# Attention context moved to feature rows by transfers, in a two-FFN, one-retention block

## The chip, the cores and the metric

One core of one Trainium2 chip runs the whole block in one launch. The metric is the device time of that launch in microseconds, the median of several runs.
## The reference

For `x` of 4 batches, 1024 tokens, 128 features:

```
x = x + 0.5 * ffn(layernorm(x))
x = x + retention(layernorm(x))
x = x + 0.5 * ffn(layernorm(x))

ffn(x):  h = layernorm(x) * g1 + b1;  q, k, v = h Wq, h Wk, h Wv      # 16 heads of 8
         x = x + (softmax(q k^T / sqrt(8)) v) Wo
         m = layernorm(x) * g2 + b2
         p = softmax(m Wg); the two largest of 8 experts, weights normed to sum 1
         return x + sum over the two of weight * (gelu(m W1[e] + b1[e]) W2[e] + b2[e])
```

The retention is causal, linear and decayed by 0.96875 a token. The attention part of the two `ffn` calls ("layers" below) is where the change is.

## The kernel before, in words

**Tiling.** The 64 heads (4 batches of 16) are worked in 16 groups of four heads, group `g` belonging to batch `g // 4`. A group has 16 steps `s`. Steps 0 to 7 belong to the first half of the 1024 queries, 8 to 15 to the second; in each step the four heads' scores for 512 queries against 128 keys are computed.

**A step.** PE computes scores with keys on partitions (`score`, L1564), ScalarE takes the exponential of each 128x512 piece (L837) into `pbuf`, and PE multiplies it with the values, two steps later (`weigh`, L1593), into one PSUM bank that holds, for each head, 8 rows of context and one row of softmax denominators (the values carry a column of ones). Scores live in a ring of three PSUM banks. So that the exponentials stay in range, each query's maximum is found ahead, one group earlier: PE computes the scores again with queries on partitions (`top`, L1578) into two pairs of banks used in turn (the "maxima's ring"), and VectorE reduces each 128x1024 pair to its maxima (L1012). GpSimd splits the negated maxima in three bf16 parts (`split_max`), SP turns them by a transposing transfer, stores them to DRAM and loads them as three more rows of the query stack `qs` (`stack_max`, L409 to L423), so that the score matmul subtracts them. `load_stacks` (L393) loads the query and key stacks of a group, 24 transfers.

**Context before.** When a half's eight steps are done, ScalarE copies the accumulator bank to `ct` (`keep_context`, L814). PE turns it with four transposes into a slot of the maxima's ring (`turn_context`), and VectorE takes the reciprocals of the denominators from there (L997) and multiplies (L1000) into `cx`, tokens on partitions. It does so in step 4 for the group before's second half and in step 12 for the present group's first half. Once a batch is complete, PE turns `cx` back to features on partitions (job "cx", L1515), ScalarE copies it to `cxt` (L776), and PE multiplies by Wo (job "wo", L1519).

**The order around it.** Every engine's order is written out by loops over `g` and `s`. Jobs of a finished batch are put between the steps of the next groups by `asides(g)`: of batch b, chunk 2b in group 4b+4 and chunk 2b+1 in group 4b+5 (a chunk is 512 tokens): "cx" in step 0, "wo" in step 2, later "zt" and "lg" for the gate. GpSimd adds the residual (`residual`, L556) and norms; VectorE takes its statistics in step 6. PE works the jobs in order: a job that waits holds up everything behind it. `LATE` has those of the last batch, which run beside the expert stage (`mix`). `clear_rows` clears a DRAM scratch with 52 transfers from SP in layer 0, eight parts spread over groups -1 to 6. SP's order in a group is: stacks of group g+2, second maxima of g, first maxima of g+1, clears.

Of the kernel before, what the change touches and what calls it, by code (L numbers as in the profile page):

```python
# [89 lines left out]
def asides(g):  # L90
# [7 lines left out]
    if b is not None and gi < 2:  # L98
        put(0, "cx", 2 * b + gi)
        put(2, "wo", 2 * b + gi)  # L100
# [26 lines left out]
LAST = CHUNKS - 1  # L127
LATE = (("wo", LAST - 1), ("cx", LAST), ("wo", LAST), ("zt", LAST - 1), ("lg", LAST - 1), ("zt", LAST),
# [26 lines left out]
def max_slots():  # L155

    order = []
    for layer in range(2):
        for g in range(-1, GROUPS):
            for s in range(16):  # L160
                if g + 1 < GROUPS:
                    order += [(layer, "m", g + 1, s, 0), (layer, "m", g + 1, s, 1)]
                if s == 4 and g >= 1:
                    order.append((layer, "ctx", g - 1, 1))
# [52 lines left out]
def macaron(nc, x_in, small_in, w, out):  # L217
    with ExitStack() as ctx:  # L218
# [9 lines left out]
        cx = qkv[:, 0:TILES * D]  # L228
# [17 lines left out]
        cxt, mtf = ([sb(f"{n}{i}", [P, 512])[:, :] for i in range(2)] for n in ("cxt", "mtf"))  # L246
# [22 lines left out]
        with ExitStack() as phase:  # L269
# [14 lines left out]
            rden = at_("rden", [P, 2, 16])  # L284
        with ExitStack() as phase:
# [29 lines left out]
        part_dram = nc.dram_tensor("part_scratch", [2, BATCH, 2, 3, P, SEQ], BF16, kind="Internal").ap()  # L315
        nm_dram = nc.dram_tensor("nm_scratch", [2, 48, P], BF16, kind="Internal").ap()
# [16 lines left out]
        pv_done, ct_ready = sem("pv_done"), sem("ct_ready")  # L333
        split_done = [sem("k_split"), sem("q_split")]
# [43 lines left out]
        def _(sp):  # L378
# [45 lines left out]

            def attend(layer):
# [80 lines left out]
        def _(pool):  # L506
# [28 lines left out]
            def split_max(layer, g, half):  # L535
# [11 lines left out]
                pool.tensor_tensor(col[:, 2], r, col[:, 1], ALU.subtract).then_inc(nm_ready, 1)  # L547

# [129 lines left out]
            def attend(layer):  # L678
# [60 lines left out]
        def _(act):  # L739
# [15 lines left out]
            def aside(layer, job):  # L755
# [19 lines left out]
                elif what == "cx":  # L775
                    act.activation(cxt[job[1] % 2], bank, ACT.Copy).then_inc(s_taken, 1)  # L776
# [64 lines left out]
            def late_aside(layer, job):  # L841
# [5 lines left out]
                if what == "cx":  # L847
                    ins = act.activation(cxt[job[1] % 2], bank, ACT.Copy)
# [97 lines left out]
        def _(dve):  # L946
# [44 lines left out]
            def context(layer, g, half):  # L991
# [6 lines left out]
                tile = (g // 4) * KT + 4 * half  # L998
                dst = cx[:, tile * D:(tile + 4) * D].rearrange("p (t n) -> p t n", t=4)
                dve.tensor_tensor(dst[:, :, g % 4 * 32:g % 4 * 32 + 32].rearrange("p t (h n) -> p t h n", h=GH),  # L1000
                                  src[:, :, :, 0:DH], rd.unsqueeze(3).broadcast_to([P, 4, GH, DH]),
                                  ALU.mult).then_inc(max_taken, 1)

# [463 lines left out]
        def _(pe):  # L1467
# [7 lines left out]

            def s_slot(*key):
# [13 lines left out]
            def aside(layer, job):  # L1490
# [20 lines left out]
                elif what == "cx":  # L1511
                    c = job[1]
                    pe.wait_ge(max_taken, M_SLOT[layer, "ctx", 4 * (c // 2) + 3, c % 2] + 1)
# [340 lines left out]
```

## Time and profile before

| | us |
|---|---|
| median of 3 runs | 1913.16 (1912.44 to 1913.28) |
| the profiled execution's own time | 1914.12 |
| its span, first to last instruction | 1912.2 |
| DVE busy | 1501.3 (79%) |
| ACT busy | 1397.7 (73%) |
| PE busy (matmuls overlap, ends modelled) | 1720.7 (90%) |
| POOL busy | 643.3 (34%) |

The shares are means over stages with different limits: attention of layer 0, its expert stage, the retention, and the same two stages again. The two attention stages last about 650 us each (VectorE's maximum reductions run from 46.7 to 700.1 us in layer 0, from 1038.9 to 1685 in layer 1). What the change is worth is to be read there, from what a group of heads costs each engine and from what ends the waits at its edges.

### The profile page before, as it was taken

To read this page: it belongs to the slowest core of one execution; us is meant where nothing else is said; L and a number is where in the kernel's file an instruction comes from. 1 tells how busy PE (TensorE), PEld (TensorE's weight loads), DVE (VectorE), ACT (ScalarE), POOL (GpSimd) and SP (SyncE) were. 2 spreads that over 40 slices of the span, in tenths; PEclk is the share of its full clock that TensorE was granted. 3 is DMA by queue.
4 is the path that set the end of the run, shared out by engine and by line. 5 is a ranking of instruction groups with operands and counts; after the bars stand their busy time and mean duration, and the time that the engine had idled before them with its cause. 6 is when DMAs were issued, how large, how long until landed. Compare 5 with 4: busy or idle time off the path is not lost. (4 is left out here: it accounts for less than half of the span.)

```text
span 1912.2 us, 41418 instructions
## 1 busy us (share of the span) xinstructions
PE 1720.7 (90%) x15628; PEld 754.9 (39%) x15628; DVE 1501.3 (79%) x2306; ACT 1397.7 (73%) x2709; POOL 643.3 (34%) x1036
## 2 busy tenths in 40 slices
PE   3879999999999998998496799999999999998994
PEld 2322223223223235898273222232223223237894
DVE  4979999999999973544555999999999999935544
ACT  4479998998898986443234589988998998894441
POOL 4700033153243332575014600141333153243663
PEclk9889999999999999999696999999999999999997
DMA  3332232210010003675203200100100110024676
GB/s 118 129 135 77 84 116 96 99 44 20 22 43 27 15 18 122 199 247 167 88 1 99 86 22 20 37 22 20 37 28 21 34 47 20 5 88 134 217 244 200
DMA packets 93204, 155.15 MB, mean 81 GB/s; under 512 B 29712, under 2 KB 56848, under 8 KB 93008
## 3 DMA queue, kind: packets, MB, share of 16 engines
q1 hardware_dynamic: 83920, 133.78, 22.1%
q0 software_dynamic: 9088, 18.76, 2.8%
q8 instruction: 123, 2.02, 0.4%
q14 instruction: 73, 0.60, 0.1%
HBM read 93.93 MB, written 56.44 MB: 79 GB/s over the span
## 5 line engine op out<-in xcount | busy, mean ns | idle before, releaser
L1012 DVE TENSOR_REDUCE nmax<-ps 128x2 f32<-128x1024 f32 x1024 | 1180.9, 1215 | 91.5 <-PE ps L1578 89.1
L837 ACT ACTIVATE pbuf<-ps 128x512 f32<-128x512 f32 x2048 | 1106.4, 597 | 132.9 <-PE ps L1564 111.6
L1593 PE MATMUL ps<-pbuf,vst 128*32 128x256 f32 x8192 | 655.1, 392 | 19.8 <-ACT ct L814 19.8
L1578 PE MATMUL ps<-ks,qs 48*128 48x512 bf16 x2048 | 398.6, 387 | 28.6 <-DVE nmax L1012 19.6
L1564 PE MATMUL ps<-qs,ks 51*128 51x512 bf16 x2048 | 410.1, 389 | 12.7 <-DMA qs<-nm_scratch 12.1
L1593 PEld LDWEIGHTS ps<-pbuf,vst 128*32 128x32 f32 x8192 | 163.8, 108 | 398.7 <-issue 228.2
L1564 PEld LDWEIGHTS ps<-qs,ks 51*128 51x128 bf16 x2048 | 103.9, 93 | 422.1 <-ACT pbuf L837 354.2
L544 POOL CAST nm<-negm 128x16 bf16<-128x16 f32 x64 | 13.0, 203 | 718.5 <-DVE negm L1020 718.5
L886 ACT ACTIVATE mh<-ps,wt 128x256 f32<-128x256 f32 x312 | 126.1, 470 | 144.5 <-PE ps L1702 144.5
L674 POOL DMA_INDIRECT y_scratch<-ysb,goes x156 | 151.2, 969 | 86.0 <-DVE ysb L1365 50.7
L1702 PE MATMUL ps<-mx,wt 128*128 128x256 f32 x624 | 151.8, 387 | 3.1 <-DVE mx L1347 3.1
L1714 PE MATMUL ps<-wt,mh 128*128 128x128 f32 x1248 | 152.8, 276 | 0.0
L1714 PEld LDWEIGHTS ps<-wt,mh 128*128 128x128 f32 x1248 | 146.7, 193 | 0.1
L645 POOL DMA_INDIRECT rows_scratch<-zn,idx x128 | 124.5, 972 | 54.9 <-issue 50.8
L1578 PEld LDWEIGHTS ps<-ks,qs 48*128 48x128 bf16 x2048 | 100.9, 95 | 100.4 <-DVE nmax L1012 70.9
L1702 PEld LDWEIGHTS ps<-mx,wt 128*128 128x128 f32 x624 | 114.6, 194 | 16.6 <-DVE mx L1347 3.9
L1353 DVE TENSOR_TENSOR my<-ps,wt 128x256 f32<-128x256 f32 x78 | 33.1, 424 | 89.6 <-PE ps L1714 89.5
L1347 DVE TENSOR_SCALAR mx<-ps,small 128x256 f32<-128x256 f32 x78 | 42.4, 543 | 59.2 <-PE ps L1694 59.2
L997 DVE RECIPROCAL rden<-ps 128x16 f32<-128x16 f32 x64 | 15.9, 248 | 57.2 <-PE ps L1473 57.2
L1473 PE MATMUL ps<-small,qkv 128*128 128x128 f32 x128 | 23.9, 317 | 40.1 <-ACT qkv L751 36.5
L770 ACT ACTIVATE qkv<-ps 128x512 f32<-128x512 f32 x32 | 19.1, 596 | 50.3 <-PE ps L1502 30.7
L1502 PE MATMUL ps<-ah,small 128*128 128x512 f32 x64 | 45.2, 819 | 4.0 <-ACT ah L762 4.0
(236 smaller groups left out, 1225.6 us busy)
## 6 DMA issues: line engine op xcount, KB each, us to landing
wt<-in_w SPq DMA_DIRECT2D x78, 578.0 KB, 3.9
rows_scratch<-wt SPq DMA_DIRECT2D x52, 417.5 KB, 4.4
part_scratch<-qkv SPq DMA_DIRECT2D x32, 384.0 KB, 2.6
ks<-part_scratch SPq DMA_DIRECT2D x384, 32.0 KB
qs<-part_scratch SPq DMA_DIRECT2D x384, 32.0 KB
xt<-rows_scratch SPq DMA_DIRECT2D x78, 130.0 KB
qkv<-y_scratch SPq DMA_DIRECT2D x16, 512.0 KB, 7.1
y_scratch<-ysb,goes POOLq DMA_INDIRECT x156
```

The lines of the kernel that those rows point to most:

```text
L645: pool.indirect_dma_start(rows_dram, bass.IndirectOffsetOnAxis(ap=idx[:, b * KT + t, k:k + 1], axis=0), zn2[:, b % 2, k, t, :], None).then ...
L674: pool.indirect_dma_start(y_dram, bass.IndirectOffsetOnAxis(ap=goes[n % NY][:, h:h + 1], axis=0), ysb[n % NY][:, h, :], None).then_inc(y_s ...
L837: act.activation(pbuf[:, step % 3, u, :], ps[:, s_bank(i), :], ACT.Exp, scale=SCALE).then_inc(s_taken, 1)
L886: act.activation(mh[n % 2][:, f, :], ps[:, 2 + 2 * (n % 2) + f // 2, f % 2 * SLOTS:f % 2 * SLOTS + SLOTS], ACT.Gelu_apprx_tanh, bias=wt[n ...
L1012: dve.tensor_reduce(nmax[:, half, kh, 4 * j + 2 * u:4 * j + 2 * u + 2], ps[:, bank:bank + 2, :], AX.X, ALU.max, negate=True).then_inc(max_ ...
L1347: dve.tensor_scalar(mx[n % 2][:, :], ps[:, 2 + 2 * (n % 2), 0:SLOTS], cols[:, 2:3], cols[:, 3:4], ALU.mult, ALU.add).then_inc(mx_ready, 1)
L1502: mm(ps[:, bank, :], wqkv_sb[:, first:first + D], ah[c % 2], start=True, stop=True).then_inc(s_filled, 1)
L1564: mm(ps[:, bank, :], ks[G % 3][rows, u // 2, s % 8 * P:(s % 8 + 1) * P], qs[G % 3][rows, u // 2, s // 8 * 512:s // 8 * 512 + 512], start=True,
L1578: last = mm(ps[:, bank + hb, :], qs[G % 3][rows, pair, first:first + P], ks[G % 3][rows, pair, kh * 512:kh * 512 + 512], start=True, stop= ...
L1593: last = mm(ps[32 * u:32 * u + 32, PV_BANK, cut], vst[G % 2][:, s % 8, u, :], pbuf[:, (G * 16 + s) % 3, u, cut], start=(s % 8 == 0 and par ...
L1702: last = mm(ps[:, 2 + 2 * (n % 2) + f // 2, f % 2 * SLOTS:f % 2 * SLOTS + SLOTS], wt[n % NWT][:, f * P:(f + 1) * P], mx[n % 2][:, :], star ...
L1714: last = mm(ps[:, 6 + n % 2, h * D:(h + 1) * D], mh[n % 2][:, f, h * P:(h + 1) * P], wt[n % NWT][:, FF + f * P:FF + (f + 1) * P], start=(f ...
```

## The change

1. `send_heads`: SP no longer leaves `ct` to PE but sends it. One transfer puts the four denominator rows in a DRAM scratch, and four put the heads' 8 rows each to their 8 feature partitions of `heads_in`, which lies where `cx` lay. ScalarE's next copy to `ct` now waits for these five.
2. The denominators of a chunk's four groups are loaded as 128 partitions of 64 (`den`), VectorE takes one reciprocal of them (`shares`), and `send_shares` writes them to DRAM and loads them with eight transfers, one for each feature of a head, beside the heads. GpSimd multiplies (`share`), and Wo waits for that (`heads_ready`). This is placed at the groups in `SHARED_AT`: 4, 8, 12 for batches 0 to 2, and 15 for the first three groups of batch 3 (`far_groups`).
3. Only the last group's context still goes by TensorE and VectorE, and its features are turned with `turn_heads` to partitions 96 to 127.
4. In SP's queue the second maxima of a group stand ahead of the stack loads. The clears begin with group 0 and end with group 5.

The core of the diff:

```diff
     if b is not None and gi < 2:
-        put(0, "cx", 2 * b + gi)
-        put(2, "wo", 2 * b + gi)
+        put(3, "wo", 2 * b + gi)
...
+SHARED_AT = {min(4 * b + 4, GROUPS - 1): 2 * b for b in range(BATCH)}
...
+def far_groups(c):
+
+    return (min(4 * (c // 2) + 4, GROUPS - 1) - 4 * (c // 2))
...
+            def send_heads(layer, g, half):
...
+                sp.wait_ge(ct_ready, 2 * (layer * GROUPS + g) + half + 1)
...
+                sp.dma_start(den_dram[half, gi * GH:(gi + 1) * GH, :], ct[DH::32, :]).then_inc(den_written, 16)
+                for h in range(GH):
+                    to = slice(gi * 32 + h * DH, gi * 32 + (h + 1) * DH)
+                    sp.dma_start(heads_in[to, c % 4, 0, :], ct[32 * h:32 * h + DH, :]).then_inc(heads_sent[half], 16)
+                if gi == far_groups(c) - 1:
+                    far = far_groups(c) * 32
+                    sp.wait_ge(den_written, 16 * (2 * (layer * (GROUPS - 1) + g) + half + 1))
+                    sp.dma_start(den[0:far, half, :], den_dram[half].rearrange("h (a n) -> (h a) n", a=8)[0:far, :]
+                                 ).then_inc(den_landed, 16)
+
+            def send_shares(layer, c):
...
+                sp.wait_ge(share_ready, n + 1)
...
+                sp.dma_start(share_dram[half].rearrange("h (a n) -> (h a) n", a=8)[0:far, :],
+                             den[0:far, half, :]).then_inc(share_written, 16)
+                sp.wait_ge(share_written, 16 * (n + 1))
+                for d in range(DH):
+                    sp.dma_start(heads_in[d:far:DH, c % 4, 1, :], share_dram[half, 0:far // DH, :]
+                                 ).then_inc(share_landed, 16)
...
                 for g in range(-1, GROUPS):
+                    if g in SHARED_AT:
+                        send_shares(layer, SHARED_AT[g])
+                    if g >= 0:
+                        stack_max(layer, g, 1)
+                    if g >= 1:
+                        send_heads(layer, g - 1, 1)
                     if g + 2 < GROUPS:
                         load_stacks(layer, g + 2)
-                    if g >= 0:
-                        stack_max(layer, g, 1)
...
                     if g + 1 < GROUPS:
                         stack_max(layer, g + 1, 0)
+                    if g in SHARED_AT:
+                        send_shares(layer, SHARED_AT[g] + 1)
+                    if 0 <= g < GROUPS - 1:
+                        send_heads(layer, g, 0)
...
-                    if layer == 0 and g < 7:
-                        clear_rows(range(CLEARS * (g + 1) // 8, CLEARS * (g + 2) // 8))
+                    if layer == 0 and 0 <= g < 6:
+                        clear_rows(range(CLEARS * g // 6, CLEARS * (g + 1) // 6))
...
+            def share(layer, c):
+
+                far = far_groups(c) * 32
+                pool.wait_ge(heads_sent[c % 2],
+                             16 * GH * (layer * (GROUPS - 1) + 4 * (c // 2) + far_groups(c)))
+                pool.wait_ge(share_landed, 16 * DH * (layer * CHUNKS + c + 1))
+                pool.tensor_tensor(heads_in[0:far, c % 4, 0, :], heads_in[0:far, c % 4, 0, :],
+                                   heads_in[0:far, c % 4, 1, :], ALU.mult).then_inc(heads_ready, 1)
...
                     if g >= 0:
                         split_max(layer, g, 1)
+                    if g in SHARED_AT:
+                        share(layer, SHARED_AT[g])
...
                         scatter(layer, b, range(KT // 2, KT))
+                    if g in SHARED_AT:
+                        share(layer, SHARED_AT[g] + 1)
...
                 act.wait_ge(pv_done, 16 * G + 8 * half + 8)
+                sent = layer * (GROUPS - 1) + g
+                if half and g < GROUPS - 1:
+                    act.wait_ge(heads_sent[0], 16 * GH * (sent + 1))
+                    act.wait_ge(den_written, 16 * (2 * sent + 1))
+                elif g and not half:
+                    act.wait_ge(heads_sent[1], 16 * GH * sent)
+                    act.wait_ge(den_written, 16 * 2 * sent)
                 act.activation(ct[:, :], ps[:, PV_BANK, :], ACT.Copy).then_inc(ct_ready, 1)
...
+            def shares(layer, c):
+
+                far = far_groups(c) * 32
+                dve.wait_ge(den_landed, 16 * (layer * CHUNKS + c + 1))
+                dve.reciprocal(den[0:far, c % 2, :], den[0:far, c % 2, :]).then_inc(share_ready, 1)
...
-                        if s == 4 and g >= 1:
-                            context(layer, g - 1, 1)
-                        if s == 12 and g >= 0:
+                        if s == 15 and g + 1 in SHARED_AT:
+                            shares(layer, SHARED_AT[g + 1])
+                        if s == 9 and g in SHARED_AT:
+                            shares(layer, SHARED_AT[g] + 1)
+                        if s == 12 and g == GROUPS - 1:
                             context(layer, g, 0)
...
                 elif what == "wo":
-                    pe.wait_ge(s_taken, S_SLOT[layer, "cx", job[1]] + 1)
+                    pe.wait_ge(heads_ready, layer * CHUNKS + job[1] + 1)
...
-                        if s == 4 and g >= 1:
-                            turn_context(layer, g - 1, 1)
-                        if s == 12 and g >= 0:
+                        if s == 12 and g == GROUPS - 1:
                             turn_context(layer, g, 0)
```

**SP at the start of layer 0.** From the part writes of chunks 6 and 7 (`part_scratch`) on. `ks2` and `qs2` are the stacks of group 2, `nmt` and `nm_scratch` the maxima on their way, `wt0` the zeros of the clears. Before:

```order
L390 DMA part_scratch<-qkv 128x3x512 x4
L450 DMA rows_scratch<-wt0 128x835 x6
L407 DMA ks2<-part_scratch 8x2x1024 x12
L407 DMA qs2<-part_scratch 8x2x1024 x12
L413 DMA_TRANSPOSE nmt<-nm 128x1x128
L417 DMA nm_scratch<-nmt 48x128
L422 DMA qs0<-nm_scratch 3x2x512 x2
```

And in the changed kernel:

```order
L400 DMA part_scratch<-qkv 128x3x512 x4
L423 DMA_TRANSPOSE nmt<-nm 128x1x128
L427 DMA nm_scratch<-nmt 48x128
L432 DMA qs0<-nm_scratch 3x2x512 x2
L417 DMA ks2<-part_scratch 8x2x1024 x12
L417 DMA qs2<-part_scratch 8x2x1024 x12
L423 DMA_TRANSPOSE nmt<-nm 128x1x128
L427 DMA nm_scratch<-nmt 48x128
L432 DMA qs1<-nm_scratch 3x2x512 x2
L446 DMA den_scratch<-ct 4x512
L449 DMA qkv<-ct 8x512 x4
L504 DMA rows_scratch<-wt0 128x835 x8
```

The maxima of group 0 pass 24 loads, and six clears leave this place. Behind the first maxima of group 1 the first sends appear, and eight clears behind them.

**VectorE around the start of group 4**, where batch 0 is complete. `nmax` are the maximum reductions, and `negm` joins a half's maxima, one reduction into step 0 or step 8. Before, from step 12 of group 3 to step 6 of group 4:

```order
L997 RECIPROCAL rden<-ps 128x16
L1000 TENSOR_TENSOR qkv<-ps,rden 128x4x32
L1012 TENSOR_REDUCE nmax<-ps 128x2 x7
L1020 TENSOR_TENSOR negm<-nmax 128x16
L1012 TENSOR_REDUCE nmax<-ps 128x2 x9
L997 RECIPROCAL rden<-ps 128x16
L1000 TENSOR_TENSOR qkv<-ps,rden 128x4x32
L1012 TENSOR_REDUCE nmax<-ps 128x2 x4
L1131 BN_STATS st<-x 128x6 x4
```

In the changed kernel, from step 8 of group 3 to step 6 of group 4, `den` being the gathered denominators (line numbers are now those of the changed kernel):

```order
L1098 TENSOR_TENSOR negm<-nmax 128x16
L1090 TENSOR_REDUCE nmax<-ps 128x2 x15
L1080 RECIPROCAL den<-den 128x64
L1090 TENSOR_REDUCE nmax<-ps 128x2
L1098 TENSOR_TENSOR negm<-nmax 128x16
L1090 TENSOR_REDUCE nmax<-ps 128x2 x13
L1211 BN_STATS st<-x 128x6 x4
```

Both context pairs are gone, and one reciprocal of `den` stands at the end of group 3, one reduction ahead of the `negm` of step 0.

**PE in steps 0 to 3 of group 4.** L1564 and L1578 are the score and top matmuls, L1593 the product with the values. Before, L1473 turns `cx` and L1520 multiplies by Wo:

```order
L1473 MATMUL ps<-small,qkv 128x128 x4
L1578 MATMUL ps<-ks,qs 128x512 x2
L1593 MATMUL ps<-pbuf,vst 32x256 x4
L1564 MATMUL ps<-qs,ks 128x512 x2
L1578 MATMUL ps<-ks,qs 128x512 x2
L1593 MATMUL ps<-pbuf,vst 32x256 x4
...
L1564 MATMUL ps<-qs,ks 128x512 x2
L1520 MATMUL ps<-small,cxt 128x128 x4
```

In the changed kernel these stand around the Wo product, L1606, of step 3:

```order
L1664 MATMUL ps<-ks,qs 128x512 x2
L1679 MATMUL ps<-pbuf,vst 32x256 x4
L1650 MATMUL ps<-qs,ks 128x512 x2
L1606 MATMUL ps<-small,qkv 128x128 x4
L1664 MATMUL ps<-ks,qs 128x512 x2
```

The transposes of `cx` are gone from step 0, and the Wo product, which now reads `heads_in` in `qkv`, has moved from step 2 to step 3.

## Rows read from the trace of the kernel before

**Rows 1.** Groups by line: busy us, mean ns, idle before and releaser.

```profile
L1012 DVE TENSOR_REDUCE nmax<-ps 128x2 f32<-128x1024 f32 x1024 | 1180.9, 1215 | 91.5 <-PE ps L1578 89.1
...
L814 ACT ACTIVATE ct<-ps 128x512 f32<-128x512 f32 x64 | 38.7, 605 | 2.7 <-PE ps L1593 2.7
...
L997 DVE RECIPROCAL rden<-ps 128x16 f32<-128x16 f32 x64 | 15.9, 248 | 57.2 <-PE ps L1473 57.2
L564 POOL TENSOR_TENSOR x<-x,wo_out 128x512 f32<-128x512 f32 x12 | 15.3, 1272 | 1.0
```

**Rows 2.** Busy time by stretch: us, each engine's (instructions), PEclk, DMA, GB/s.

```profile
129.20:242.80 113.60, 111.04 (x1178) 29.38 (x1176) 112.96 (x115) 106.50 (x198) 6.24 (x27) 1.00 0.27 95
```

**Rows 3.** VectorE's timeline, half a plain group: start, us, what.

```profile
148.14 0.25 DVE L997 RECIPROCAL rden<-ps 128x16 f32<-128x16 f32 x1
...
148.71 8.01 DVE L1012 TENSOR_REDUCE nmax<-ps 128x2 f32<-128x1024 f32 x7
...
167.07 0.25 DVE L997 RECIPROCAL rden<-ps 128x16 f32<-128x16 f32 x1
```

**Rows 4.** PE's timeline in group 5, catching up.

```profile
301.67 0.39 PE L1564 MATMUL ps<-qs,ks 51*128 51x512 bf16 x2
...
302.77 0.39 PE L1564 MATMUL ps<-qs,ks 51*128 51x512 bf16 x2
```

**Rows 5.** VectorE's timeline in groups 4 and 5, idle time in brackets.

```profile
250.99 1.23 DVE L1012 TENSOR_REDUCE nmax<-ps 128x2 f32<-128x1024 f32 x1 [0.73 <-PE ps L1578]
...
256.74 6.88 DVE L1012 TENSOR_REDUCE nmax<-ps 128x2 f32<-128x1024 f32 x6 [1.05 <-PE ps L1578]
...
293.23 1.22 DVE L1012 TENSOR_REDUCE nmax<-ps 128x2 f32<-128x1024 f32 x1 [0.82 <-PE ps L1578]
```

**Rows 6.** SP's issues at the start of layer 0.

```profile
92.07 5.38 SPq L450 DMA_DIRECT2D rows_scratch<-wt  x6
...
108.24 1.15 SPq L413 DMA_TRANSPOSE nmt<-nm  x1
110.49 0.33 SPq L417 DMA_DIRECT2D nm_scratch<-nmt  x1
111.88 1.49 SPq L422 DMA_DIRECT2D qs<-nm_scratch  x2
...
135.17 4.05 SPq L407 DMA_DIRECT2D ks<-part_scratch  x12
```

**Rows 7.** PE's timeline, the first score of group 0's second half.

```profile
114.77 0.61 PE L1564 MATMUL ps<-qs,ks 51*128 51x512 bf16 x2 [9.36 <-DMA qs<-nm_scratch]
```

**Rows 8.** VectorE's waits, 105 to 129, then 1097 to 1115: us, times, longest.

```profile
DVE nmax L1012 <- PE ps L1578: 10.9, 4, 9.3
...
DVE nmax L1012 <- PE ps L1578: 4.9, 5, 2.6
```

**Rows 9.** Busy time by stretch, layer 1.

```profile
1102.00:1105.00 3.00, 3.00 (x22) 0.54 (x20) 2.03 (x2) 1.95 (x4) 0.59 (x3) 0.50 0.05 11
```

**Rows 10.** VectorE's timeline, two other reciprocals.

```profile
14.97 0.35 DVE L976 RECIPROCAL rstd<-sd 128x32 f32<-128x32 f32 x1 [1.71 <-ACT sd L743]
...
344.31 0.20 DVE L1156 RECIPROCAL gs<-gs 128x8 f32<-128x8 f32 x1
```

**Rows 11.** PE's timeline in group 4, the Wo product.

```profile
255.25 1.13 PE L1520 MATMUL ps<-small,cxt 128*128 128x128 f32 x8 [0.16 <-ACT pbuf L837]
```

**Rows 12.** Transfers on the page: count, KB each, us to landing.

```profile
wt<-in_w SPq DMA_DIRECT2D x78, 578.0 KB, 3.9
rows_scratch<-wt SPq DMA_DIRECT2D x52, 417.5 KB, 4.4
```

**Rows 13.** Timelines at the end of layer 0's attention.

```profile
703.62 1.13 POOL L645 DMA_INDIRECT rows_scratch<-zn,idx  x1 [0.67 <-POOL idx L634]
...
726.48 0.36 SPq L475 DMA_DIRECT2D xt<-rows_scratch  x1
...
739.10 0.38 PE L1694 MATMUL ps<-small,xt 128*128 128x128 f32 x2
```

More of the change, by code:

```diff
@@ L162, in max_slots @@
                     order += [(layer, "m", g + 1, s, 0), (layer, "m", g + 1, s, 1)]
-                if s == 4 and g >= 1:
-                    order.append((layer, "ctx", g - 1, 1))
-                if s == 12 and g >= 0:
+                if s == 12 and g == GROUPS - 1:
                     order.append((layer, "ctx", g, 0))
@@ L227, in macaron @@
         qkv = sb("qkv", [P, 3 * TILES * D])
-        cx = qkv[:, 0:TILES * D]
+        heads_in = qkv[:, 0:4096].rearrange("p (c a n) -> p c a n", c=4, a=2)
         small = sb("small", [P, sum(w for _, w in SMALL)])
@@ L245, in macaron @@
         wo_out, x2, x2b = (sb(n, [P, 512])[:, :] for n in ("wo_out", "x2", "x2b"))
-        cxt, mtf = ([sb(f"{n}{i}", [P, 512])[:, :] for i in range(2)] for n in ("cxt", "mtf"))
+        mtf = [sb(f"mtf{i}", [P, 512])[:, :] for i in range(2)]
         zn2 = sb("zn2", [P, 2, 2, KT, WIDE])
@@ L284, in macaron @@
             rden = at_("rden", [P, 2, 16])
+            cx = at_("cx", [P, 2, 4, 4 * DH])
+            den = at_("den", [P, 2, 64])
         with ExitStack() as phase:
@@ L315, in macaron @@
         part_dram = nc.dram_tensor("part_scratch", [2, BATCH, 2, 3, P, SEQ], BF16, kind="Internal").ap()
+        den_dram = nc.dram_tensor("den_scratch", [2, HEADS, 512], F32, kind="Internal").ap()
+        share_dram = nc.dram_tensor("share_scratch", [2, HEADS, 512], F32, kind="Internal").ap()
         nm_dram = nc.dram_tensor("nm_scratch", [2, 48, P], BF16, kind="Internal").ap()
@@ L333, in macaron @@
         pv_done, ct_ready = sem("pv_done"), sem("ct_ready")
+        den_written, den_landed, share_ready = sem("den_written"), sem("den_landed"), sem("share_ready")
+        share_written, share_landed, heads_ready = sem("share_written"), sem("share_landed"), sem("heads_ready")
+        heads_sent = [sem(f"heads_sent{i}") for i in range(2)]
         split_done = [sem("k_split"), sem("q_split")]
@@ L423, in stack_max @@
                                  src[hb]).then_inc(nm_stacked[half], 16)
+            def send_heads(layer, g, half):
+                b, gi = g // 4, g % 4
+                c = 2 * b + half
+                n = layer * CHUNKS + c
+                sp.wait_ge(ct_ready, 2 * (layer * GROUPS + g) + half + 1)
+                if gi == 0:
+                    if c >= 4:
+                        sp.wait_ge(s_filled, S_SLOT[layer, "wo", c - 4] + 1)
+                    if n >= 2:
+                        sp.wait_ge(den_landed, 16 * (n - 1))
+                sp.dma_start(den_dram[half, gi * GH:(gi + 1) * GH, :], ct[DH::32, :]).then_inc(den_written, 16)
[8 more added lines that the diff above has]
+            def send_shares(layer, c):
+                half, far, n = c % 2, far_groups(c) * 32, layer * CHUNKS + c
+                sp.wait_ge(share_ready, n + 1)
+                if n >= 2:
+                    sp.wait_ge(share_landed, 16 * DH * (n - 1))
+                if c >= 4:
+                    sp.wait_ge(heads_ready, n - 3)
+                sp.dma_start(share_dram[half].rearrange("h (a n) -> (h a) n", a=8)[0:far, :],
[4 more added lines that the diff above has]
+                                 ).then_inc(share_landed, 16)
             def attend(layer):
@@ L1474, in turn4, with turn_heads @@
                 return last
+            def turn_heads(bank, c):
+                for j in range(4):
+                    last = mm(ps[96:128, bank, j * P:(j + 1) * P], cx[:, c % 2, j, :], ident, start=True, stop=True)
+                return last
             def s_slot(*key):
@@ L1512, in aside @@
                     c = job[1]
-                    pe.wait_ge(max_taken, M_SLOT[layer, "ctx", 4 * (c // 2) + 3, c % 2] + 1)
+                    pe.wait_ge(max_taken, M_SLOT[layer, "ctx", GROUPS - 1, c % 2] + 1)
                     bank = s_slot(layer, *job)
-                    turn4(bank, cx[:, c * 512:(c + 1) * 512]).then_inc(s_filled, 1)
+                    turn_heads(bank, c).then_inc(s_filled, 1)
                 elif what == "wo":
-                    pe.wait_ge(s_taken, S_SLOT[layer, "cx", job[1]] + 1)
+                    pe.wait_ge(heads_ready, layer * CHUNKS + job[1] + 1)
                     bank = s_slot(layer, *job)
                     for j in range(4):
-                        last = mm(ps[:, bank, j * P:(j + 1) * P], cxt[job[1] % 2][:, j * P:(j + 1) * P], wo_sb[:, :],
+                        last = mm(ps[:, bank, j * P:(j + 1) * P], heads_in[:, job[1] % 4, 0, j * P:(j + 1) * P], wo_sb[:, :],
                                   start=True, stop=True)
@@ L1629, in attend @@
                         weigh_late(layer, g, s, 1)
-                        if s == 4 and g >= 1:
-                            turn_context(layer, g - 1, 1)
-                        if s == 12 and g >= 0:
+                        if s == 12 and g == GROUPS - 1:
                             turn_context(layer, g, 0)
@@ L1650, in late_aside @@
                     pe.wait_ge(max_taken, M_SLOT[layer, "ctx", GROUPS - 1, 1] + 1)
-                    last = turn4(bank, cx[:, c * 512:(c + 1) * 512])
+                    last = turn_heads(bank, c)
                 elif what == "wo":
                     c = job[1]
+                    pe.wait_ge(heads_ready, layer * CHUNKS + c + 1)
                     if c == LAST:
@@ L1659, in late_aside @@
                     for j in range(4):
-                        last = mm(ps[:, bank, j * P:(j + 1) * P], cxt[c % 2][:, j * P:(j + 1) * P], wo_sb[:, :],
+                        last = mm(ps[:, bank, j * P:(j + 1) * P], heads_in[:, c % 4, 0, j * P:(j + 1) * P], wo_sb[:, :],
                                   start=True, stop=True)
```

8 lines of the change are left out of this document (3 added, 5 removed).

## The prediction, made before the run

> **What bounds the kernel now.** I read five views in this order: the groups of instructions by line, the busy time by stretch, VectorE's timeline, the waits, and SP's timeline. The groups give the size of the stage: 1024 maximum reductions of 1215 ns on VectorE [rows 1]. The stretch 129 to 243 us (three groups of heads in which no mixing work of an earlier batch runs) has VectorE busy 112.96 of 113.60 us [rows 2]. So in a plain group VectorE sets the pace. Its timeline shows what one half of a group costs: from one context reciprocal to the next is 167.07 - 148.14 = 18.93 us, of which the reciprocal L997 and the product L1000 behind it take 148.71 - 148.14 = 0.57 us and sixteen reductions nearly all the rest, 1.13 us each (seven in 8.01 us, less the 0.08 by which starts overlap ends) [rows 3].
>
> How near is the next bound? Where PE has fallen behind and catches up, two scores follow each other at 302.77 - 301.67 = 1.10 us [rows 4]. Sixteen such half steps are 17.6 us, and the copy of the accumulator on ScalarE adds up to 0.6 (605 ns) [rows 1]: 18.2 us. Without its context pair VectorE needs 18.93 - 0.57 = 18.36 us. VectorE stays the bound, by 0.16 us, so the whole 0.57 can come off, and hardly more could.
>
> **The change, part by part.**
>
> Contexts. In each layer 29 pairs stand in iterations in which VectorE sets the pace (first halves of groups 0 to 14, second halves of 0 to 13); only the last group keeps its two. 58 x 0.57 = 33.1 us. PE's four transposes per half go with them; they fed the same ring, so nothing is left waiting for them. Were the PE and ScalarE loop 0.2 us slower per half than read above, 58 x 0.2 = 12 us of this would be lost: low end 21.
>
> The transposes of the joined context ("cx"). In groups 4, 8, 12 and the group after each, PE interleaves a "cx" aside in step 0 and the Wo product in step 2. VectorE starves for 0.73 us after the first and 1.05 after the second in group 4, for 0.82 after "cx" in group 5 [rows 5]. The "cx" asides of three batches go, in two layers: 6 x (0.73 + 0.82) = 9.3 us. The Wo asides stay, one step later.
>
> Maxima first in the queue. SP at the start of layer 0 issues the clears at 92.07, then 24 stack loads for group 2, and only then, at 108.24, the transpose of group 0's second maxima; the last store into the stack goes out behind 111.88 [rows 6]. PE stood 9.36 us for it [rows 7]. In the new order this transpose stands right behind the part writes that end at 92. The maxima's parts are then nearly ready, so the chain 108.24 to 113.4, plus about 1.4 us to land, moves some 15 us forward, ahead of PE's need at 105.4. The loads of group 2 that it passes are late by 5 us but are not used until group 1, 20 us on. VectorE's idle time around this place is 10.9 us in four waits, and 4.9 us in five at the same place of layer 1 [rows 8]: 15.7 us. This counts the slow steps behind each stall too: in layer 1 the granted clock read 0.50 at 1102 to 1105 us, the level of 1.2 GHz [rows 9], behind a stall whose first wait on VectorE is 2.6 us. Low end 10, if something else in the prologue is late next.
>
> New reciprocals. Sixteen of 128x64, two of them in iterations without reductions, so 14 count. A 128x8 took 0.20 and a 128x32 0.35 us [rows 10]: 6 ns per added element, so 0.55 for 64, and 14 x 0.57 = 8.0 us with issue. Bounds: 0.35 and twice that, 5 to 10.
>
> Sends. 60 half groups send one denominator piece and four head pieces each, 300 issues, with 16 gathers, 16 share writes and 128 spreads. A stack load takes SP 4.05 / 12 = 0.34 us to issue [rows 6]. By that a group's sends are 10 x 0.34 = 3.4 us. SP's present round is 8.1 of loads and 2 x 5.3 of maxima (108.24 to 113.4), 19 us of a 37.9 us group, with up to 8 more for clears in layer 0; so SP stays under the group even at the 1.49 / 2 = 0.75 us an issue of the stacked store in the same view. The waits that ScalarE gains ahead of its accumulator copy are for sends issued 15 us earlier: hidden. Cost 0. If that cover went, 60 copies would each hold PE; the next part prices the one place where it matters.
>
> The wait of Wo for the shares. The first half's reciprocal of each batch stands at the very end of groups 3, 7 and 11, and Wo, which needs its result, in step 3 of the next group. Between lie a share write (issue to the dependent issue 111.88 - 110.49 = 1.39 us by the maxima's store [rows 6]), eight spreads (8 x 0.34 = 2.7), about 1.4 us for the last to land, and POOL's product, 1.27 us by L564 [rows 1] with 0.1 of handover: 6.9 us. PE reaches Wo when? Before, it began 255.25 [rows 11], 5.0 us behind the end of group 3's last reduction (250.99 - 0.73 = 250.26 [rows 5]). Without the "cx" stall, one step later (2.27) and with the reciprocal ahead (0.57), that is 7.1 us, or 6.5 behind the reciprocal's end; PE can have run ahead by up to one half step, 5.5. The wait is 0.4 to 1.4; I take 1.0. Six such places, and about 3 us once in layer 0, where eight clears are issued just ahead and one takes 4.4 us to land [rows 12]: 9 us. High end: spreads at 0.75 us make 10.2, a wait of 4.2 each, and the clock falls as it did in layer 1, where 4.9 us were lost for a first idle of 2.6 [rows 8]: 2.3 more. 6 x 6.5 + 3 = 42. Low end 2.
> The Trainium skill, page DMA: Bandwidth & Descriptors, section Anatomy of one DMA, puts the fixed cost of a transfer at about 2.0 us, most of it the receipt of the write, and its rules advise against many transfers under 64 KB. The row shows 1.39 for a 12 KB store. By the page the write and the last landing would be 2.0 us each, the wait 2.1, and this term 16 instead of 9.
>
> The end of the layer. In group 15 POOL's product for chunk 6 stands ahead of the last steps of the gate, so the scatter of batch 2 begins about 6 us later than the 703.62 of [rows 13]. It sets the load of the first MoE rows at 726.48, and PE turns them at 739.10. 726.5 + 6 + 2.5 to land is 735: still ahead of PE, which saves 0.5 there itself. Cost 0, between -1 and +4.
>
> **Sum.** 33.1 + 9.3 + 15.7 - 8.0 - 9 = 41. The profiled execution took 1914.1 us, 1.9 above its span of 1912.2 and 1.0 above the median of the runs shown, 1913.16. 1914.1 - 41 = 1873.1, and from the median 1872: I say 1873.
>
> **The rivals.**
> Each dependent transfer costs what the transposing one does, 110.49 - 108.24 = 2.25 us from issue to the next step [rows 6]. 2.25 for the write, 2.7 of issues, 1.9 to land behind the last and 1.4 are 8.3, a wait of 2.3: 6 x 2.3 + 3 = 17 instead of 9, so 1881. For it: the shares are 32 KB in pieces of 256 bytes, the maxima 12 KB. Against: the 1.39 of the plain store. The skill's fixed cost, named above, lies between the two rows.
> The spread is slow and the clock falls. For: one kind of small transfer already issues at 0.75 and not 0.34. Against: that one has 3 rows, the spread 16, and the 8-row loads issue at 0.34. 42 instead of 9: 1906.
> PE and ScalarE take over. For: their loop is only 0.16 us behind VectorE by half a group. Against: PE's own transposes leave that loop as well. 12 us less: 1885.
> The reorder gives nothing, since another transfer of the prologue is as late. Against: PE named the maxima as the last releaser. 1889.
> Slower: Wo waits for the whole chain at the price of large transfers. Mechanism: write and spread each wait behind other traffic, 3.9 us to land as the weights do [rows 12], 6.0 to issue eight. 3.9 + 6.0 + 3.9 + 1.4 = 15.2, a wait of 9.2 with 2.3 for the clock at six places: 69 instead of 9, so 1933. It decides from a chain of about 12 us, where wait and clock, 6 x (6 + 2.3), eat the 50 us that the other terms leave. Against: the queue is nearly idle at those places except once, behind the clears.
>
> **How the numbers follow.** My forecast 0.58; dearer transfers 0.12; slow spread 0.10; PE and ScalarE 0.10; no gain from the reorder 0.05; slower 0.05. A difference of 0.2% (3.8 us) is what a measurement of this kernel can tell from none. All cases but the last are faster; the upper tail of the slow spread reaches the old time. Faster 0.90, same 0.04, slower 0.06. The forecast's own terms, at the ends of contexts (21), reciprocals (5 to 10), Wo (2) and reorder (10), give 1863 to 1893, rarely together; the slow spread and the slower case stay outside above. Range 1862 to 1895.
>
> **What would show each step.** In the profile after: the pair that answers to L997 and L1000 stands there 4 times instead of 64; a plain half group lasts 18.4 us between maxima; PE has no long wait for the stacked maxima in either layer, and no half-speed stretch behind it; a 128x64 reciprocal takes about 0.55 us, 16 times; PE waits for POOL's product ahead of Wo about 1 us, six times, longest in group 4 of layer 0; ScalarE has no wait for DMA ahead of its accumulator copy. It would be wrong if a plain half group stayed near 18.9 us (then VectorE was not the bound), or if PE's wait ahead of Wo came to 4 us or more.

## The result and the profile after

The changed kernel takes 1900.63 us (median of 4 runs, 1899.19 to 1902.56), the kernel before 1913.22 beside it: a ratio of 0.9931, 95% interval 0.9915 to 0.9947. That is 12.6 us less, where 40 were forecast (1873, range 1862 to 1895). The profiled execution has a span of 1897.4 us, 14.8 under the 1912.2 of before.

The groups of instructions after the change (busy us, mean ns, idle time before and its releaser) show that the work went where the change sends it:

```profile
L1090 DVE TENSOR_REDUCE nmax<-ps 128x2 f32<-128x1024 f32 x1024 | 1176.1, 1212 | 104.5 <-PE ps L1664 103.0
...
L1080 DVE RECIPROCAL den<-den 128x64 f32<-128x64 f32 x12 | 6.5, 539 | 0.0
...
L1071 DVE RECIPROCAL rden<-ps 128x16 f32<-128x16 f32 x4 | 1.0, 257 | 34.2 <-PE ps L1553 34.2
```

The context reciprocal stands there 4 times instead of 64 [rows 1]. But VectorE's idle time ahead of the reductions has grown from 91.5 to 104.5 us, though the stalls of [rows 8] are gone. So a new wait has come in. VectorE's timeline of a plain half group shows what the contexts gave:

```profile
125.97 18.18 DVE L1090 TENSOR_REDUCE nmax<-ps 128x2 f32<-128x1024 f32 x16
144.07 0.16 DVE L1098 TENSOR_TENSOR negm<-nmax 128x16 f32<-128x16 f32 x1
144.15 2.34 DVE L1090 TENSOR_REDUCE nmax<-ps 128x2 f32<-128x1024 f32 x2
```

Sixteen reductions without a gap, and the next half begins 144.15 - 125.97 = 18.18 us later; it was 18.93 [rows 3]. SP's timeline at the start of layer 0 shows the new order, the transpose of the second maxima first and the loads behind it:

```profile
92.63 1.14 SPq L423 DMA_TRANSPOSE nmt<-nm  x1
96.45 0.34 SPq L427 DMA_DIRECT2D nm_scratch<-nmt  x1
97.84 1.48 SPq L432 DMA_DIRECT2D qs<-nm_scratch  x2
99.37 4.19 SPq L417 DMA_DIRECT2D ks<-part_scratch  x12
```

The store into the stack goes out at 97.84 where it was 111.88 [rows 6]. VectorE's waits (us, times, longest) around this place, from 80 to 115 us in layer 0 and from 1063 to 1090 in layer 1, where [rows 8] have 10.9 and 4.9:

```profile
DVE nmax L1090 <- PE ps L1664: 1.1, 1, 1.1
...
DVE nmax L1090 <- PE ps L1664: 0.2, 1, 0.2
```

The two waits left stand one half ahead of that place, and stood there in the kernel before as well (1.06 and 0.23). Of those of [rows 8] none is left.

The new wait stands ahead of the Wo product. The instructions of its line, with what PE waited for (us, times):

```profile
  POOL qkv L609: 26.9, 6
```

One of the six, in group 8 of layer 0, on SP's timeline and then PE's. The reciprocal L1080 ended at 401.36:

```profile
401.39 0.34 SPq L464 DMA_DIRECT2D share_scratch<-den  x1
403.07 4.97 SPq L468 DMA_DIRECT2D qkv<-share_scratch  x8
```

```profile
407.21 0.39 PE L1650 MATMUL ps<-qs,ks 51*128 51x512 bf16 x2
410.88 2.08 PE L1606 MATMUL ps<-small,qkv 128*128 128x128 f32 x8 [3.28 <-POOL qkv L609]
412.89 0.61 PE L1664 MATMUL ps<-ks,qs 48*128 48x512 bf16 x2
413.43 1.08 PE L1679 MATMUL ps<-pbuf,vst 128*32 128x256 f32 x8
```

The eight spreads (the loads of the shares in `send_shares`) alone take SP 4.97 us to issue. PE is done at 407.60, 6.24 us behind the reciprocal, and stands 3.28 us. Behind the wait the Wo product takes 2.08 us where it took 1.13 [rows 11], and the stretch from 409.5 to 416.3 shows why (busy us of PE, PEld, DVE, ACT, POOL; PEclk; DMA; GB/s):

```profile
409.50:416.30 6.80, 5.42 (x30) 2.42 (x30) 2.00 (x2) 1.68 (x3) 6.54 (x8) 0.50 0.06 13
```

The granted clock is 0.50, the level of 1.2 GHz. The same low level stands behind all six waits. In group 4 of layer 0 the wait is longest. There eight clears stand ahead of the share write in SP's queue:

```profile
228.78 6.82 SPq L504 DMA_DIRECT2D rows_scratch<-wt  x8
235.65 1.01 SPq L464 DMA_DIRECT2D share_scratch<-den  x1
240.80 4.98 SPq L468 DMA_DIRECT2D qkv<-share_scratch  x8
```

```profile
248.81 2.08 PE L1606 MATMUL ps<-small,qkv 128*128 128x128 f32 x8 [8.04 <-POOL qkv L609]
```

Here 5.15 us lie between the share write and the first spread, 1.68 at 401.39. That the clears do it is tested below.

To see where the gain went I measured every half group: from the start of the first of its sixteen reductions to the start of the next half's first (the last half of a layer ends with its last reduction). Summed over both layers, as a difference to the kernel before in us: the first four halves of each layer (prologue, 8), the plain halves behind them (10), the halves with mixing work, the jobs of a finished batch, on PE (40), and the six in which the first Wo product of a batch stands. The last columns are the sum of the four and the difference of the spans. The kernels below the first are the experiments.

| kernel | median | prologue | plain | mixing | Wo halves | sum | span |
|---|---|---|---|---|---|---|---|
| changed | 1900.6 | -17.2 | -7.3 | -26.4 | +34.8 | -16.1 | -14.8 |
| before, new queue order | 1900.6 | -16.3 | 0.0 | -0.1 | 0.0 | -16.5 | -13.6 |
| changed, old queue order | 1910.4 | -3.6 | -6.9 | -22.6 | +32.3 | -0.8 | -7.0 |
| four spreads | 1885.8 | -14.7 | -7.4 | -26.0 | +22.9 | -25.2 | -30.9 |
| one spread | 1868.6 | -12.3 | -6.9 | -26.4 | +1.9 | -43.7 | -44.8 |
| one spread, clears in 5 iterations | 1869.1 | -10.9 | -6.9 | -24.9 | -2.6 | -45.3 | -43.5 |
| one spread, clears in 6 iterations | 1863.0 | -14.5 | -7.1 | -26.2 | -3.6 | -51.4 | -50.6 |

Attention is where the edits act. Sum and span differ by -6 to +3 us; that lies in the rest of the program and is about what single profiled executions differ by. The prologue differs as well, from -10.9 to -17.2 among kernels with the new queue order. None of this is explained here.

### The profile page after: what moved, and what is told of

It is laid out like the page before. It is cut to its first block and busy times, and to the rows that moved or that the text cites. A ratio compares the mean times of both kernels' runs of the same rounds, so it can differ in the third digit from the quotient of the medians.

```text
span 1897.4 us, 41267 instructions
## 1 busy us (share of the span) xinstructions
PE 1687.8 (89%) x15356; PEld 739.4 (39%) x15356; DVE 1474.5 (78%) x2202; ACT 1393.0 (73%) x2697; POOL 663.2 (35%) x1052
## 5 line engine op out<-in xcount | busy, mean ns | idle before, releaser
L1090 DVE TENSOR_REDUCE nmax<-ps 128x2 f32<-128x1024 f32 x1024 | 1176.1, 1212 | 104.5 <-PE ps L1664 103.0
L1433 DVE TENSOR_TENSOR my<-ps,wt 128x256 f32<-128x256 f32 x78 | 33.1, 424 | 90.0 <-PE ps L1799 89.9
L609 POOL TENSOR_TENSOR qkv<-qkv 128x512 f32<-128x512 f32 (+1 forms) x16 | 20.3, 1270 | 111.9 <-DMA qkv<-share_scratch 111.8
L1553 PE MATMUL ps<-small,qkv 128*128 128x128 f32 x64 | 13.4, 345 | 36.5 <-ACT qkv L818 36.5
```

The costliest lines, as they stand in the source:

```text
L1090: dve.tensor_reduce(nmax[:, half, kh, 4 * j + 2 * u:4 * j + 2 * u + 2], ps[:, bank:bank + 2, :], AX.X, ALU.max, negate=True).then_inc(max_ ...
```

## The experiments

**One spread, four spreads.** The theory is that SP's issues make the chain too long. The rivals are that the bytes land late whoever issues them, or that PE's loop takes back what the wait gives. The edit keeps every byte and changes only how many transfers bring them:

```diff
-                for d in range(DH):
-                    sp.dma_start(heads_in[d:far:DH, c % 4, 1, :], share_dram[half, 0:far // DH, :]
+                rows = far // SPREADS
+                for i in range(SPREADS):
+                    src = share_dram[half, i * rows // DH:(i + 1) * rows // DH, :]
+                    sp.dma_start(heads_in[i * rows:(i + 1) * rows, c % 4, 1, :],
+                                 src.unsqueeze(1).broadcast_to([rows // DH, DH, 512])).then_inc(share_landed, 16)
```

> The changed kernel with the shares spread by one transfer of 128 rows (each of 16 source rows read eight times) instead of eight transfers of 16 rows; the same bytes. Theory (issue price): in the changed kernel Wo waits because the eight spreads take SP 5.0 to 6.3 us to issue. With one issue the chain from the reciprocal's end to the product's end falls from 9.3-10.4 us to 4.9-5.8, under the 5.5 us after which PE arrives; the PE waits of 3.1 to 4.3 us at five places vanish, the one of 8.0 behind the clears falls to about 4, no half-speed stretch stands at the five, and the time is about 1865 us (1860 to 1871). Rival (landing): the 256 KB take as long to land whoever issues them; the chain stays over 9 us and the time within 4 us of 1900.6. Rival (PE bound): PE's wait goes, but the halves with asides are bound by PE anyway, and less than 15 us is gained: above 1885.

> The same with four transfers of 32 rows each, the same bytes. Issue price: four issues of about 0.6 us are 2.5 us less than eight; PE's waits fall from 3.1-4.3 us to 0.6-1.8 at five places, and the time by 6 x 2.5 = 15 us and up to 8 more where PE then no longer falls to half speed: 1877 to 1886. Landing: unchanged, 1897 to 1904. PE bound: 1890 or more.

Measured: one spread 1868.59 us (ratio 0.9768, 0.9750 to 0.9786), four 1885.76 (0.9865, 0.9847 to 0.9882). One spread lies where the issue price put it and far from both rivals. Four lie at the upper end of its range and exclude the landing rival, but are only 4 us under the 1890 of the PE-bound one; against that rival the one spread decides. With one spread, SP and PE in group 8 of layer 0:

```profile
399.76 0.34 SPq L465 DMA_DIRECT2D share_scratch<-den  x1
401.46 0.62 SPq L471 DMA_DIRECT2D qkv<-share_scratch  x1
```

```profile
406.20 1.16 PE L1609 MATMUL ps<-small,qkv 128*128 128x128 f32 x8 [0.23 <-POOL qkv L612]
```

The issue fell from 4.97 to 0.62 us, though the one large transfer lands later behind it: 2.6 to 2.9 us from the end of the issue to POOL's product, against 1.5 to 1.7 with eight. So the chain is 6.0 to 6.4 us at the five places and not the 4.9 to 5.8 expected, close to PE's arrival at 6.24. PE's wait here is 0.23 us, and Wo is back at 1.16. PE's waits ahead of Wo sum to 26.9 us with eight spreads, 18.6 with four and 5.0 with one, of which 4.3 stand behind the clears. With four the waits at the five places are 1.9 to 2.7 us, longer than the 0.6 to 1.8 expected, as 2.7 to 3.4 us lie between the end of the last issue and the product.

The kernel with four spreads also separates the wait from the clock. Two of its six places, on PE's timeline, with the granted clock of the stretches 1219 to 1224 and 1539 to 1544 below:

```profile
1219.63 1.16 PE L1609 MATMUL ps<-small,qkv 128*128 128x128 f32 x8 [1.92 <-POOL qkv L612]
...
1539.50 2.07 PE L1609 MATMUL ps<-small,qkv 128*128 128x128 f32 x8 [2.63 <-POOL qkv L612]
```

```profile
1219.00:1224.00 5.00, 4.37 (x44) 1.88 (x46) 2.85 (x3) 2.54 (x5) 4.91 (x7) 1.00 0.04 10
1539.00:1544.00 5.00, 4.50 (x22) 2.22 (x22) 1.23 (x1) 0.90 (x2) 4.91 (x7) 0.52 0.05 11
```

At the first the clock stayed at 1.00, and this half is 1.16 us longer than before; at the second it read 0.52, and the half is 4.69 longer. The waits differ by 0.71 us, the halves by 3.53: some 2.8 us go with the low clock. Of the other three places without clears, the one with a wait of 2.25 us kept the clock (its half is 1.50 longer than before), those with 2.51 and 2.66 did not (3.25 and 4.46 longer).

**The queue order, alone and undone.** In the changed kernel the loads go ahead of the second maxima again and the clears back to iterations -1 to 6. In the kernel before, the same lines are changed the other way:

```diff
+                    if g + 2 < GROUPS:
+                        load_stacks(layer, g + 2)
                     if g >= 0:
                         stack_max(layer, g, 1)
                     if g >= 1:
                         send_heads(layer, g - 1, 1)
-                    if g + 2 < GROUPS:
-                        load_stacks(layer, g + 2)
...
-                    if layer == 0 and 0 <= g < 6:
-                        clear_rows(range(CLEARS * g // 6, CLEARS * (g + 1) // 6))
+                    if layer == 0 and g < 7:
+                        clear_rows(range(CLEARS * (g + 1) // 8, CLEARS * (g + 2) // 8))
```

> The changed kernel with the old order of SP's queue: loads of group g+2 ahead of the second maxima, the clears in iterations -1 to 6. The prediction's term: both prologue stalls come back, 15.7 us: 1916. Rival (another transfer is as late): within 4 us of 1900.6.

> The kernel before with nothing but the new order of SP's queue. The prediction's term: 15.7 us less than before, 1897.5 (1893 to 1903), and neither a PE wait of more than 2 us for the stacked maxima nor the half-speed stretch behind it in either layer. Rival: within 4 us of 1913. If the term holds here too, the rest of the change by itself comes out a few us slower than nothing.

Measured: the old order in the changed kernel 1910.38 us (ratio to before 0.9987, 0.9975 to 1.0), 9.8 more than the changed kernel. The new order in the kernel before 1900.58 (0.9938, 0.9917 to 0.9958), 13.3 less. Both move the way the term says, by somewhat less than its 15.7. In the attention halves the new order alone gives 16.3, so the term is there in its size. In that kernel PE has no wait for the stacked maxima any more. The edit also moves the clears: of the 16.3 us, 5.3 are from layer 1, which has no clears, and how the 11.0 of layer 0 divide between loads and clears is not shown. The undo found less to lose: its prologue is 13.6 us longer than the changed kernel's, 17.2 - 3.6. PE's first scores of the second half of group 0 in it, layer 0 and layer 1:

```profile
113.31 0.61 PE L1650 MATMUL ps<-qs,ks 51*128 51x512 bf16 x2 [7.93 <-DMA qs<-nm_scratch]
...
1096.76 0.39 PE L1650 MATMUL ps<-qs,ks 51*128 51x512 bf16 x2 [0.92 <-DMA qs<-nm_scratch]
```

In layer 0 the stall of [rows 7] is back (9.36 there). In layer 1 it is only 0.92. Why it is shorter there was not pursued.

The kernel before with this order alone is as fast as the whole change. By the medians everything else in the change comes out at nothing: contexts, "cx" and reciprocals against Wo's wait.

**What an issue costs.** Fifty-six transfers in fours, ahead of the first part writes:

```diff
+                four(*[(heads_in[d:128:8, 0, 1, :], rows[0:16, :]) for d in range(4)])
+                four(*[(heads_in[16 * d:16 * d + 16, 1, 1, :], rows[0:16, :]) for d in range(4)])
+                four(*[(heads_in[8 * d:8 * d + 8, 2, :, :],
+                        rows[0:16, :].rearrange("(p a) n -> p a n", a=2)) for d in range(4)])
...
+                four(*[(heads_in[:, d, 0, :], rows[0:128, :]) for d in range(4)])
+                four(*[(heads_in[8 * d:8 * d + 8, 1, 0, :], small[8 * d:8 * d + 8, 0:512]) for d in range(4)])
...
+                four(*[(heads_in[:, d, 1, :], rows[0:16, :].unsqueeze(1).broadcast_to([16, 8, 512])) for d in range(4)])
+                four(*[(heads_in[d:128:8, 0, 1, 0:128], rows[0:16, 0:128]) for d in range(4)])
```

> The changed kernel with 56 more transfers on SP ahead of the first layer's part writes, in fours of one form, each four landed before the next; their data is not used. They time SP's issue of forms: 16 rows of 2 KB to partitions 8 apart (the spread), to 16 adjacent partitions, to 8 partitions of 4 KB (the stack load's form), 8, 4, 12, 32 and 128 rows of 2 KB, SBUF to SBUF with 8 and 16 rows, 4 and 16 rows read eight times each, and 16 rows of 512 bytes. If the distance between partitions sets the price, the spread takes about 0.59 us and 16 adjacent rows 0.30. If the number of partitions in a row of 2 KB does, both take 0.59, the stack load's form 0.30. If the number of rows does, 128 take longer than 16. The time of this kernel tells nothing.

SP's timeline; the second column is the issue time of four. In order: 16 rows of 2 KB to partitions 8 apart (the spread), 16 adjacent, 8 partitions of 4 KB (the stack load's form), 8 adjacent rows of 2 KB, 12 rows to partitions 8 apart, 128 adjacent rows, 8 rows from SBUF to SBUF (a head's send), 16 rows read eight times each (the one spread), and 16 rows of 512 bytes to partitions 8 apart:

```profile
11.31 2.56 SPq L558 DMA_DIRECT2D qkv<-in_x  x4
...
15.29 1.74 SPq L558 DMA_DIRECT2D qkv<-in_x  x4
...
18.86 1.31 SPq L558 DMA_DIRECT2D qkv<-in_x  x4
...
21.87 1.29 SPq L558 DMA_DIRECT2D qkv<-in_x  x4
...
27.03 3.15 SPq L558 DMA_DIRECT2D qkv<-in_x  x4
...
34.88 1.78 SPq L558 DMA_DIRECT2D qkv<-in_x  x4
...
40.25 2.74 SPq L558 DMA_DIRECT2D qkv<-small  x4
...
53.55 2.51 SPq L558 DMA_DIRECT2D qkv<-in_x  x4
...
59.91 2.41 SPq L558 DMA_DIRECT2D qkv<-in_x  x4
```

A quarter of each: 0.64, 0.44, 0.33, 0.32, 0.79, 0.45, 0.69, 0.63, 0.60 us. The spread costs about twice the stack load, which has the same 32 KB. Bytes do not set it: 512 bytes a row cost about what 2 KB do. Rows alone do not either: 128 adjacent rows cost what 16 do, and 12 rows to partitions 8 apart more than 16. The distance between partitions is part of it (0.64 against 0.44), but 16 adjacent rows are not at the price of 8, which is the stack load's, so none of the three guesses holds whole. What sets the price stays open. The Trainium skill, page Perfetto Trace Analysis, section Per-instruction lifecycle: what the profiler-reported window actually captures, says that the reported window of such a transfer on the issuing engine holds the making of its descriptors and not the movement of the data. The two forms that differ only in bytes agree with it, 2.56 and 2.41 us.

**The clears.** One spread leaves a wait of 4.3 us behind the clears in group 4 of layer 0.

```diff
-                    if layer == 0 and 0 <= g < 6:
-                        clear_rows(range(CLEARS * g // 6, CLEARS * (g + 1) // 6))
+                    if layer == 0 and g in CLEAR_AT:
+                        i, n = CLEAR_AT.index(g), len(CLEAR_AT)
+                        clear_rows(range(CLEARS * i // n, CLEARS * (i + 1) // n))
+CLEAR_AT = (0, 1, 2, 4, 5)
```

> The one-transfer spread, and no clears in iteration 3, so that none stand ahead of the first share write of layer 0 (the same 48 go in iterations 0, 1, 2, 4 and 5). If the 4.3 us of PE's wait that the one-transfer kernel keeps at that place come from the clears (share write to spread 5.24 us there, 1.48 elsewhere), the wait goes and the time falls by 4 to 6 us from 1868.6, to about 1863.5. If the spread's own data is what is late there, nothing changes. Against the kernel before with the new queue alone (1900.6) that would put contexts, cx and new reciprocals together at 37 us; the prediction's terms for these are 33.1 + 9.3 - 8.0 = 34.4.

(There are 52 clears, not 48.) Measured 1869.11 us (ratio 0.9744, 0.9719 to 0.9770): no gain by the median, but the five runs lie between 1856.92 and 1870.50, so it is unclear. In the profiled one, of 1870.50, the wait of PE did go, and the Wo halves gained 4.5 us. But VectorE's timeline in group 3 has a new one:

```profile
241.34 0.55 DVE L1085 RECIPROCAL den<-den 128x64 f32<-128x64 f32 x1 [1.46 <-DMA den<-den_scratch]
```

The gather of the denominators is late. The profiled run also lost 1.4 us more in its prologue and began its reductions 1.9 us later. SP's timeline says that its longer round is the cause, here the last clears ahead of that gather and then the same in the kernel of the next run:

```profile
199.55 10.55 SPq L509 DMA_DIRECT2D rows_scratch<-wt  x11
```

```profile
192.93 8.03 SPq L509 DMA_DIRECT2D rows_scratch<-wt  x9
```

Behind the prologue SP still kept pace: in iterations 0 and 1 its transposes stand 2.4 to 3.5 us behind the end of each half's reductions. In iteration 2 and the first half of 3 they stand 5.8, 6.7 and 8.1 us behind (2.4 to 3.5 in the next run). The next run puts the clears into six iterations, `CLEAR_AT = (0, 1, 2, 4, 5, 6)`:

> The one-transfer spread, with the 52 clears in iterations 0, 1, 2, 4, 5 and 6, so 8 or 9 in each as in the changed kernel, and none in iteration 3. With five iterations of 10 or 11 the denominators' gather of batch 0 came late and VectorE waited 1.46 us for it. If the longer rounds of SP did that, the wait goes now; PE's wait for the product stays under 0.5 us at all six places, and the time is 2 to 5 us under 1868.6. If SP was late there for the prologue's own delay (it began 2 us later in that run), the wait stays and the time is 1867 to 1871.

Measured 1863.03 us (1859.27 to 1864.10; ratio 0.9726, 0.9712 to 0.9741), 5.6 under the one-spread kernel by the medians, and the intervals of the two ratios do not overlap. The wait for the gather is gone, and PE's ahead of Wo is at most 0.26 us:

```profile
235.63 0.55 DVE L1085 RECIPROCAL den<-den 128x64 f32<-128x64 f32 x1
```

```profile
242.57 1.13 PE L1611 MATMUL ps<-small,qkv 128*128 128x128 f32 x8 [0.15 <-POOL qkv L614]
```

By itself this run would not tell a longer round from a late prologue, as its prologue is faster too (-14.5 against -10.9); SP's timeline above does. This version beats both kernels: 51.2 us under the kernel before beside it (1914.26).

## Why the prediction was wrong, step by step

The step that failed is the wait of Wo for the shares, and in it one product: "eight spreads (8 x 0.34 = 2.7)". The 0.34 was the issue of a stack load. The issue rows of the trace had another price, 0.75 for the 3-row stacked store, and the prediction went by the first. The spread's row is 4.97 us for eight, 0.62 each, and 5.8 to 6.1 at three of the six places.

Its other links were sound. At the five places without clears: the share write to the first spread 1.46 to 1.69 us (1.39 forecast), the last issue to the product 1.5 to 1.7 (1.4), the product 1.26 (1.27), and PE arrives 6.24 us behind the reciprocal every time (5.5 to 6.5). The chain is 9.3 to 10.4 us instead of 6.9, and the five waits are 3.1 to 4.3 instead of 1.0; three of them pass the 4 us that the prediction named as a sign of being wrong. The sixth, behind the clears, is 8.04 where 4 were forecast. Together they are 26.9 us.

The second part of the miss is that the forecast's own case left the clock at full speed; only the rival of the slow spread priced its fall. The Wo halves are 38.4 us shorter in the last kernel of the table than in the changed one (34.8 + 3.6), 11.5 more than the waits, 1.9 a place. So the term is 38.4 and not 9, close to its high end of 42. That end was written down, and given 0.10 as the rival "the spread is slow and the clock falls" (1906); the range left it out. The table's 16.1 us for the changed kernel is this rival's 8, with its term 3.6 smaller and the other terms some 4 larger. The sentence on the Trainium skill's fixed cost (page DMA: Bandwidth & Descriptors, section Anatomy of one DMA) would have given 16: nearer, but for another reason. The figure stands there for transfers issued from GpSimd, and SP's did not meet it here, where write to first spread took about 1.5. The Trainium skill's rule to join many small transfers into a large one, on the same page, section Rules for kernel authors, is borne out by the one spread, 1868.6 us against 1900.6.

The other terms, against the table:

- Contexts, "cx" and the new reciprocals together: 33.1 + 9.3 - 8.0 = 34.4 forecast. Measured 7.3 in the plain and 26.4 in the mixing halves, 3.6 in the Wo halves once their wait is away, and two prologue halves that also lost a pair, 1.5: 38.8. A plain half gave 0.75 and not 0.57: sixteen reductions in one run take 18.18 us, where half a group without its pair took 18.36 before. That is what the prediction read for PE's and ScalarE's loop (18.2). A reciprocal took 0.54 (0.55 forecast). The three were not measured apart. The rival by which PE and ScalarE take over did not come even so: VectorE's sixteen reductions of a plain half have no gap.
- Maxima first: 15.7 forecast; 17.2 - 1.5 = 15.7 in the changed kernel's prologue, 16.3 alone, 9.8 and 13.3 by the medians. The half-speed stretches of before behind this place are gone in both layers: from 92 us in layer 0 and from 1058 us in layer 1, each to the first Wo wait, the granted clock is 1.00.
- Sends: no wait of ScalarE for a transfer ahead of its copy of the accumulator, though a head's send issues at 0.62 to 0.70 and not at 0.34. The cover holds. SP's round is however near enough to full in layer 0 that ten or eleven clears in an iteration made the gather late.
- End of the layer: POOL's product and the first scatter of layer 0:

```profile
700.80 1.27 POOL L609 TENSOR_TENSOR qkv<-qkv 96x512 f32<-96x512 f32 x1 [8.28 <-DMA qkv<-share_scratch]
...
704.32 1.13 POOL L708 DMA_INDIRECT rows_scratch<-zn,idx  x1 [0.66 <-POOL idx L697]
```

The scatter begins at 704.32 (703.62 in [rows 13]), though attention ends 9.1 us earlier: the product holds it back. PE still turns the first rows at 730.05, 9.0 us earlier than the 739.10 of [rows 13], so it cost nothing, as forecast.

With the Wo term at nothing the forecast's terms are 50.1 us, and the last kernel of the table, in which that wait is gone, gained 51.2.

## What to carry to other kernels

Price a transfer that others wait for by a row of its own form (distance between partitions, source, repeats); where the trace has none and rows for others lie a factor of two apart, keep both prices in the range, above all when the price is multiplied by eight issues on one chain. A wait of TensorE can cost more than its length: where the work behind it ran at half clock, that was 1.9 us a place in the mean. And read the chain's slack from the arrival of the waiting engine, since against an arrival at 6.24 us a chain of 6.0 to 6.4 cost next to nothing, while one of 9.3 made its half 4.4 us longer (3.84, and the 0.6 that it should have gained).

## What was not expected of the hardware

The issue time of a transfer on SP runs from 0.32 to 0.79 us over the forms above and does not follow bytes. Reading each of 16 rows eight times in one transfer brings 256 KB with one issue of 0.6 us, 2.6 to 2.9 us to POOL's product behind it. A wait of 1.92 us left TensorE at full clock at one place and one of 2.63 was followed by the lower level at another.
